# Feed-forward phases of a transformer stack: the downward product cut into eighths between the upward products, and four slots for the activated tile

**Trace summary.** The page is one execution under the profiler, slowest core; times in us unless marked ns, Lnnn a source line. Parts: engine busy times, 40 slices in busy tenths (PEclk is TensorE's granted clock), DMA queues, the critical chain, the costliest instruction groups (busy, mean ns, idle before and its releaser), DMA issues. The chain is left out here.

```text
span 1987.7 us, 36041 instructions
## 1 busy us (share of the span) xinstructions
PE 1855.6 (93%) x13584; PEld 1517.6 (76%) x13584; DVE 1102.4 (55%) x1961; ACT 1155.2 (58%) x2487; POOL 806.0 (41%) x656
## 2 busy tenths in 40 slices
PE   7999988998989999999999999999999989988885
PEld 5666666776877888888888888888888878855553
DVE  6999996887543433334333333333333355478886
ACT  6888874555226656656565656656565653255452
POOL 1000013555115544545444445444454341255664
PEclk9999998999999999999999999999999999999998
DMA  3010002001023113122232222221211110100000
GB/s 99 26 48 26 25 13 99 24 1 62 25 73 138 58 71 102 56 77 75 75 96 86 68 93 80 67 87 54 96 54 43 43 45 1 36 27 22 17 12 22
DMA packets 34810, 110.36 MB, mean 56 GB/s; under 512 B 3536, under 2 KB 12752, under 8 KB 30032
## 3 DMA queue, kind: packets, MB, share of 16 engines
q1 hardware_dynamic: 34640, 108.05, 16.0%
HBM read 101.75 MB, written 6.29 MB: 54 GB/s over the span
## 5 line engine op out<-in xcount | busy, mean ns | idle before, releaser
L1862 ACT ACTIVATE l_probs<-l_psS,l_peak 128x129 f32<-128x129 f32 x512 | 181.4, 367 | 176.5 <-DVE l_peak L1921 175.9
L1072 POOL TENSOR_TENSOR l_s_sb<-l_s_sb,l_peak 128x1024 f32<-128x1024 f32 x96 | 182.7, 1904 | 146.7 <-DVE l_peak L1174 146.5
L1811 POOL TENSOR_TENSOR l_probs<-l_probs,l_rden 128x512 f32<-128x512 f32 x128 | 133.6, 1044 | 220.5 <-DVE l_rden L1924 220.1
L1951 DVE TENSOR_TENSOR l_v<-l_psW,l_vb 128x512 f32<-128x512 f32 x128 | 88.4, 690 | 178.9 <-PE l_psW L41 178.8
L1796 POOL TENSOR_TENSOR l_w_odd<-stage,l_w_odd 128x1024 fp32r<-128x1024 f32 x48 | 114.2, 2380 | 144.7 <-ACT l_w_odd L1838 144.7
L1881 ACT ACTIVATE l_probsT<-l_psT 128x512 f32<-128x512 f32 x128 | 79.0, 617 | 155.0 <-PE l_psT L2046 155.0
L1917 DVE SCALAR_TENSOR_TENSOR l_attT<-l_psA,l_cols,l_attT 128x512 fp32r<-128x512 f32 x128 | 96.1, 751 | 130.5 <-ACT l_attT L1848 130.5
L390 DVE TENSOR_REDUCE l_peak<-l_psS 128x4 f32<-128x1024 f32 x128 | 156.2, 1220 | 12.6 <-PE l_psS L501 12.1
L2077 PEld LDWEIGHTS l_psA<-l_probsT,l_v 128*128 128x128 f32 x1024 | 126.4, 191 | 32.8 <-ACT l_probsT L1881 30.1
L1166 DVE SCALAR_TENSOR_TENSOR l_s_sb<-l_psS,l_mask 128x1024 f32<-128x1024 f32 x96 | 117.1, 1220 | 60.4 <-PE l_psS L1250 57.4
L335 ACT ACTIVATE l_probs<-l_psT 128x1024 f32<-128x1024 f32 x128 | 131.0, 1023 | 29.5 <-PE l_psT L514 22.8
(11 more groups left out here) (196 smaller groups left out, 4653.6 us busy)
## 6 DMA issues: line engine op xcount, KB each, us to landing
stage<-in_l_qkv SPq DMA_DIRECT2D x32, 1536.0 KB, 6.2
l_cT<-ctxT SPq DMA_DIRECT2D x16, 1024.0 KB, 6.5
l_raw_o<-in_l_o SPq DMA_DIRECT2D x32, 512.0 KB, 3.6
ctxT<-l_cT SPq DMA_DIRECT2D x16, 256.0 KB, 2.0
stage<-in_m_w SPq DMA_DIRECT2D x4, 1024.0 KB, 8.5
l_c_raw<-in_ctx SPq DMA_DIRECT2D x16, 128.0 KB, 2.4
l_vb<-in_l_vrows SPq DMA_DIRECT2D x8, 256.0 KB, 5.1
X<-in_x SPq DMA_DIRECT2D x1, 1792.0 KB, 9.9
```

Of the source, the lines that this page charges most:

```text
L1072: pool.tensor_tensor(s_sb[:, s % RING], s_sb[:, s % RING], peak[:, s % RING].rearrange("p (n a) -> p n a", a=1) .to_broadcast([P, UNIT, P] ...
L1811: pool.tensor_tensor(p, p, rden[:, s % 2].rearrange("p (b a) -> p b a", a=1) .to_broadcast([P, GROUP, P]), ALU.mult).then_inc(normed, 1)
L1862: ins = act.activation(probs[:, s % 2, b], psS[:, b, 0:KEYS], ACT.Exp, bias=peak[:, s % 2, b:b + 1], accum_out=den[:, s % 2, b:b + 1])
```

**Old kernel.**

- median of 3 runs: 1986.79 us (1985.03 to 1996.36)
- the profiled execution: 1989.48 us, its span 1987.7 us
- mean granted TensorE clock: 0.988
- busy in the span: PE, PEld, DVE, ACT, POOL: 93%, 76%, 55%, 58%, 41%
- first phase, first upward product to end of last downward one: 474.4 to 580.6 us
- second phase, the same: 1617.3 to 1725.9 us

**Reference program.**

```python
# layer 1 (gelu approximate=True); layer 2 the same with approximate=False
residual = hidden                                  # rows of 256
y = layer_norm(hidden, ln2_w, ln2_b)
y = jax.nn.gelu(y @ fc_w + fc_b, approximate=True) # 256 -> 1024, the upward product
y = y @ proj_w + proj_b                            # 1024 -> 256, the downward product
return residual + y
```

**Patch.** The downward product of group g - 1 is cut into eight parts of 12 matmuls (one batch, four of the eight feature tiles), and one part stands behind each upward product of group g; group 3's eight parts follow at the end. `act_out` has four slots, so ScalarE may be four tiles ahead of VectorE. The residual addition of each half group moves into VectorE's loop (half 0 behind the seventh tile of the next group, half 1 behind the first tile of the group after that), VectorE's normalisation goes behind the second tile, and what opens the next phase moves into the last group's loop.

```diff
--- before.py
+++ after.py
@@ -1310,6 +1310,8 @@
     F = 4 * D
     FT = F // P
     HALF = FT // 2
+    SLOTS = 4
+    RESIDUAL = HALF + 2
     NF, NP_ = 0, KT * F
     NW = NP_ + FT * D
     C_B, C_G, C_O = 0, FT, FT + KT
@@ -1375,7 +1377,7 @@
 
         w_proj = t.sb("w_proj", [P, 2, NW - NP_], F32R)
         hT = [ln.hT, t.sb("hT_odd", [P, 2, KT, TOK], F32R)]
-        act_out = t.sb("act_out", [P, 2, TOK])
+        act_out = t.sb("act_out", [P, SLOTS, TOK])
         y = t.sb("y", [P, 2, 2, FT, TOK], F32R)
         xb = t.sb("xb", [P, GROUP, D])
         psW = [t.bank(f"psW{i}") for i in range(2)]
@@ -1400,19 +1402,16 @@
                 pool.tensor_tensor(w_proj[:, 1, at], w_raw[:, NP_ + n * D:NP_ + (n + 1) * D],
                                    w_proj[:, 0, at].bitcast(F32), ALU.subtract).then_inc(w_lo_pool, 1)
             pool.wait_ge(cols_in, 32)
-            for g in range(NG):
-                if g > 0:
-                    if g + 1 < NG:
-                        ln.pool_rstd(pool, g + 1)
-                        pool.wait_ge(ln.s_lo, (g + 2) * KT)
-                    elif wide_next:
-                        following.pool(pool, "root")
-                    pool.wait_ge(added, 2 * g)
-                else:
-                    pool.wait_ge(ln.s_lo, 2 * KT)
+            for g in range(1, NG + 1):
+                if g + 1 < NG:
+                    ln.pool_rstd(pool, g + 1)
+                    pool.wait_ge(ln.s_lo, (g + 2) * KT)
+                elif g < NG and wide_next:
+                    following.pool(pool, "root")
+                if g > 1:
+                    pool.wait_ge(added, 2 * (g - 1))
                 for b in range(GROUP):
-                    pool.tensor_tensor(xb[:, b], X[:, g * GROUP + b:g * GROUP + b + 1, :].rearrange("p a d -> p (a d)"),
-                                       rows[:, :], ALU.add).then_inc(x_biased, 1)
+                    pool.tensor_tensor(xb[:, b], x(g - 1, b), rows[:, :], ALU.add).then_inc(x_biased, 1)
 
         @block.scalar
         def _(act):
@@ -1428,9 +1427,9 @@
                 for n in range(FT):
                     at = g * FT + n
                     act.wait_ge(fc, at + 1)
-                    if at >= 2:
-                        act.wait_ge(y_lo, at - 1)
-                    act.activation(act_out[:, n % 2], psH[n % 2][:, :], gelu, bias=cols[:, C_B + n:C_B + n + 1])\
+                    if at >= SLOTS:
+                        act.wait_ge(y_lo, at - SLOTS + 1)
+                    act.activation(act_out[:, n % SLOTS], psH[n % 2][:, :], gelu, bias=cols[:, C_B + n:C_B + n + 1])\
                         .then_inc(gelued, 1)
                     if g == 0:
                         act.wait_ge(proj_in, 16)
@@ -1438,20 +1437,22 @@
                             .then_inc(w_hi, 1)
                     if n == HALF and g + 1 < NG:
                         affine(g + 1)
+                    if g == NG - 1 and n == HALF + 1:
+                        if wide_next:
+                            act.wait_ge(ln.s_lo, NG * KT)
+                        for k in range(KT):
+                            following.act(act, f"t{k}", psW[k] if wide_next else banks[k])
+                        if wide_next:
+                            following.act(act, "round")
                 if g == 1 and not wide_next:
                     following.act(act, "split")
             if wide_next:
-                act.wait_ge(ln.s_lo, NG * KT)
-                for k in range(KT):
-                    following.act(act, f"t{k}", psW[k])
-                following.act(act, "round")
                 following.act(act, "split")
             else:
-                for n, use in enumerate(("t0", "t1", "q0", "k0")):
-                    if use == "k0":
-                        act.wait_ge(w_lo, KT)
-                        act.wait_ge(w_lo_pool, FT)
-                    following.act(act, use, banks[n % 2])
+                following.act(act, "q0", banks[0])
+                act.wait_ge(w_lo, KT)
+                act.wait_ge(w_lo_pool, FT)
+                following.act(act, "k0", banks[1])
 
         @block.vector
         def _(dve):
@@ -1461,13 +1462,12 @@
                     dve.tensor_tensor(hT[g % 2][:, 1, k], ln.full[:, k], hT[g % 2][:, 0, k].bitcast(F32), ALU.subtract)\
                         .then_inc(ln.s_lo, 1)
 
-            def residual(g):
-                dve.wait_ge(x_biased, (g + 1) * GROUP)
-                for m in range(2):
-                    dve.wait_ge(outp, g * 2 + m + 1)
-                    dve.tensor_tensor(X[:, g * GROUP + 2 * m:g * GROUP + 2 * m + 2, :],
-                                      psO[m][:, :].rearrange("p (b d) -> p b d", b=2), xb[:, 2 * m:2 * m + 2],
-                                      ALU.add).then_inc(added, 1)
+            def residual(g, m):
+                dve.wait_ge(x_biased, g * GROUP + 2 * m + 2)
+                dve.wait_ge(outp, g * 2 + m + 1)
+                dve.tensor_tensor(X[:, g * GROUP + 2 * m:g * GROUP + 2 * m + 2, :],
+                                  psO[m][:, :].rearrange("p (b d) -> p b d", b=2), xb[:, 2 * m:2 * m + 2],
+                                  ALU.add).then_inc(added, 1)
 
             for g in range(NG):
                 if g + 1 < NG:
@@ -1477,31 +1477,37 @@
                     dve.wait_ge(gelued, at + 1)
                     if n == 0 and g >= 2:
                         dve.wait_ge(outp, 2 * (g - 1))
-                    dve.tensor_copy(y[:, g % 2, 0, n], act_out[:, n % 2]).then_inc(y_hi, 1)
+                    dve.tensor_copy(y[:, g % 2, 0, n], act_out[:, n % SLOTS]).then_inc(y_hi, 1)
                     dve.wait_ge(y_hi, at + 1)
-                    dve.tensor_tensor(y[:, g % 2, 1, n], act_out[:, n % 2], y[:, g % 2, 0, n].bitcast(F32),
+                    dve.tensor_tensor(y[:, g % 2, 1, n], act_out[:, n % SLOTS], y[:, g % 2, 0, n].bitcast(F32),
                                       ALU.subtract).then_inc(y_lo, 1)
-                    if n == 0 and g + 1 < NG:
+                    if n == 0 and g >= 2:
+                        residual(g - 2, 1)
+                    if n == 1 and g + 1 < NG:
                         dve.wait_ge(ln.s_turned, (g + 1) * KT)
                         ln.dve_normalise(dve, g + 1, lambda b: x(g + 1, b))
                     if n == HALF and g + 1 < NG:
                         lo(g + 1)
-                    if wide_next and g == NG - 1 and n == 1:
-                        following.dve(dve, "statistics")
-                    if wide_next and g == NG - 1 and n == HALF + 1:
-                        dve.wait_ge(ln.s_turned, NG * KT)
-                        following.dve(dve, "normalise")
-                if g == NG - 1 and wide_next:
-                    following.dve(dve, "round")
-                    following.dve(dve, "split")
-                elif g == NG - 1:
-                    for n in range(2):
-                        following.dve(dve, f"t{n}", banks[n])
-                if g > 0:
-                    residual(g - 1)
+                    if n == RESIDUAL and g > 0:
+                        residual(g - 1, 0)
+                    if g == NG - 1 and wide_next:
+                        if n == 0:
+                            following.dve(dve, "statistics")
+                        elif n == 2:
+                            dve.wait_ge(ln.s_turned, NG * KT)
+                            following.dve(dve, "normalise")
+                        elif n == HALF + 2:
+                            following.dve(dve, "round")
+                    elif g == NG - 1 and n == HALF + 2:
+                        for k in range(KT):
+                            following.dve(dve, f"t{k}", banks[k])
                 if g == 2 and not wide_next:
                     following.dve(dve, "split")
-            residual(NG - 1)
+            residual(NG - 2, 1)
+            if wide_next:
+                following.dve(dve, "split")
+            for m in range(2):
+                residual(NG - 1, m)
 
         @block.tensor
         def _(pe):
@@ -1515,19 +1521,19 @@
                               k == 0, k == KT - 1)
                 ins.then_inc(fc, 1)
 
-            def down(g):
-                pe.wait_ge(w_lo_pool, FT)
-                pe.wait_ge(y_lo, g * FT + FT)
-                for b in range(GROUP):
-                    if b % 2 == 0 and g > 0:
-                        pe.wait_ge(added, 2 * g - 1 + b // 2)
-                    for n in range(FT):
-                        c = n * D
-                        ins = mm3(pe, psO[b // 2][:, (b % 2) * D:(b % 2 + 1) * D],
-                                  lambda s: y[:, g % 2, s, n, b * P:(b + 1) * P], lambda s: w_proj[:, s, c:c + D],
-                                  n == 0, n == FT - 1)
-                    if b % 2:
-                        ins.then_inc(outp, 1)
+            def down(g, part):
+                b, half = part // 2, part % 2
+                pe.wait_ge(w_lo_pool, (half + 1) * HALF)
```

(32 more changed lines are left out.)

**Effect.** Run time went down by 0.91%.

The changed kernel took 1972.28 us (median of 5 runs, 1969.35 to 1977.31) against 1991.67 us for the kernel before (5 runs, 1985.03 to 1996.36): a ratio of 0.9909, 95% interval 0.9887 to 0.993, so 14 to 22.5 us less; the medians lie 19.4 us apart. The profiled execution took 1977.31 us, its span 1975.5 us. The point forecast was 1969.8 us, in the range of 1962 to 1979; it was counted from a median of 1986.79 us for the kernel before (3 of these 5 runs).

What follows compares the result with a forecast made beforehand. TensorE was taken to bound both feed-forward phases, waiting inside upward stages. 18.3 + 1 - 3 = 16.3 us, rounded up to 17 for some clock, gave 1986.8 - 17 = 1969.8 us, range 1962 to 1979.

Steps and rivals of the forecast that it cites:

- groups 1 to 3: Upward stages in both phases: 9.1 us over the floor in the second, 9.2 in the first; about 18.3 us given back.
- new waits: About 1 us per phase at group 1's transposes for VectorE's backlog, 0.5 us per phase at the last block's fifth to eighth tile.
- group 0: No downward work beside it; its stages of 13.8 us lose 1.6 us each, of which the slots may return 1 in all.
- 0.7 us added for the clock: The sum of 16.3 us was rounded up to 17 for some clock.
- The floor per group: Downward block 11.5 us without a wait; upward stage some 12.2 us: 48 matmuls 11.1 us, eight transposes about 1.0 us.
- The cause of the waits: Upward stages: 1.4 us product against 1.1 us VectorE splitting plus normalisation; ScalarE waits 16.7 us for one of two slots.
- The clock: Second phase's group 1: the granted clock of 0.90 is inside the losses already counted.
- Slower by 38 us: Alternating short 512- and 256-column runs costs TensorE 0.4 us at 96 new boundaries, ending at 2007 us; slower by over 1%: 0.05.
- The next phase: Its weight splits have 13 us after the last upward product, need about 6, and were expected to be hidden.

**Why the prediction was right, and where its reasons were not.**

The time was forecast at 1969.8 us, 17 us less; it came to 1972.28 us, and the two phases are 17.1 us shorter in the traces. That the sum met the traces is in part luck, since its terms missed in opposite directions: groups 1 to 3 gave 1.9 us more than forecast and 3 us of new waits did not come, while group 0 came out 4.1 us worse, and 0.7 us added for the clock had nothing behind it. The forecast was also counted from 1986.8 us, the median of three runs of the kernel before; that of five is 1991.67 us.

**The main cause.** TensorE bounds both phases, and in the kernel before it stood still in the middle of each upward stage with a whole downward block, 11.5 us of ready work, queued behind that stage. The change puts parts of the block where it stood still. With the eighths and only two slots the phases took 97.4 and 100.2 us, to a tenth as with four, and with four slots but the block whole they took 106.3 and 107.7 us against 106.1 and 108.6 before. With nothing changed but two halves of the block set between the upward products they took 98.6 and 99.6 us. So the order of the downward work is the gain, and the slots are not.

**The floor per group: right within 0.3 us.** It was put at 12.2 us upward plus 11.5 us downward, 23.7 us. Measured, groups 1 and 2 take 23.4 us each with eighths, in both phases, and TensorE is busy without a gap, so the upward part is 11.9 us; its eight transposes take 0.79 us from start to start (1638.90 to 1639.69), where 1.0 us was put. The sum expected 18.3 us from groups 1 to 3; they gave 20.2 us, and 0.3 us in each of six groups is most of the difference. The first phase's group 2 had also been read short: its upward stage took 14.7 us (517.81 to 532.48) and not 14.5.

**The cause of the waits: wrong in part.** The prediction said that VectorE's 1.1 us of splitting per tile, with its normalisation, paces the upward stages against 1.4 us of TensorE, and that ScalarE lacked slots. In the kernel before TensorE waited for the normalised tokens (`xn`) at the transposes and for ScalarE at the eighth upward product. Groups 1 and 2 of its second phase:

```profile
1639.35 2.19 PE L621 MATMUL m_psW<-ident,xn 128*128 128x128 f32 x8 [1.94 <-DVE xn L615]
1641.19 5.62 PE L41 MATMUL m_psH<-m_hT_odd,w_shared 128*128 128x512 f32 x18
1647.79 1.67 PE L41 MATMUL m_psH<-m_hT_odd,w_shared 128*128 128x512 f32 x6 [0.98 <-ACT m_act_out L1433]
...
1667.15 1.74 PE L621 MATMUL m_psW<-ident,xn 128*128 128x128 f32 x8 [0.71 <-DVE xn L615]
...
1674.00 1.65 PE L41 MATMUL m_psH<-hT,w_shared 128*128 128x512 f32 x6 [1.01 <-ACT m_act_out L1433]
```

With VectorE's subtraction cut to an eighth of its width in the kernel before (0.23 us instead of 0.69 each), group 2's stage took 14.3 us, where it had been 14.7; the rate per tile was worth 0.4 us at most of the 2.8 us lost there. In group 3 it did count: that stage fell from 13.3 and 12.8 us to 11.8 and 12.1, and group 1's from 17.9 and 18.2 us to 16.2. Four slots with the block left whole moved the wait: in group 1 the transposes waited 3.1 us instead of 1.9. What held TensorE in groups 1 and 2 were two chains with a fixed place: statistics, root and normalisation ahead of the transposes, which in group 2 starts only behind the downward block, and ScalarE's four tiles for the next group (2.5 us) ahead of the gelu that frees the eighth product's bank. Where only two halves of the block were set, one at each of these places, groups 1 and 2 of both phases gave back 16.2 us, and 17.9 us with eighths; the phases together took 198.2 us, against 214.7 before and 197.6 with eighths.

Group 1 lost most. In the trace VectorE enters it with group 0's backlog, which is read from the rows and was not taken away by any run. The price of 1.1 us per tile (0.42 + 0.69) holds where GpSimd is idle; from 1629.70 to 1634.90 us, beside GpSimd's weight splits and additions, three tiles took 1.6 to 2.1 us each. No run took GpSimd's work out of that stretch, but in the run with the narrow subtraction GpSimd wrote zeros in group 0, and VectorE's normalisation there took 5.58 us instead of 2.23 and the stage 18.3 us instead of 13.9.

**The clock: inside the losses, as said, and now with its share.** The granted clock in group 1 of the second phase, in the kernel before (window, us, busy us of PE, PEld, DVE, ACT, POOL, PEclk, DMA share, GB/s):

```profile
1637.00:1639.00 2.00, 0.41 (x2) 0.00 (x0) 0.98 (x3) 0.69 (x1) 1.68 (x2) 1.00 0.13 52
1639.00:1641.00 2.00, 1.65 (x7) 1.10 (x8) 1.97 (x6) 0.00 (x0) 0.00 (x0) 0.87 0.00 0
1641.00:1643.00 2.00, 2.00 (x7) 1.66 (x6) 1.93 (x5) 0.69 (x1) 0.00 (x0) 0.50 0.00 0
1643.00:1645.00 2.00, 2.00 (x8) 1.59 (x7) 0.63 (x2) 0.90 (x2) 0.00 (x0) 0.78 0.00 0
```

TensorE stood waiting for 1.94 us, resumed, and then ran at 0.50, the lower of its two levels, 1.2 GHz. By an estimate from the last three windows this lost (0.13 + 0.50 + 0.22) x 2 us = 1.7 us, of the 6.3 us that group 1 took over 23.4; the 18 matmuls of 512 columns behind the transposes took 5.62 us, where the 18 at the start of the group took 4.29. The Trainium skill, "TensorE: Matmul & The Clock Gate", Part 1 on the HAM clock gate, says that an idle array is gated to half its clock; the 0.50 agrees. With the downward work in the gaps the clock stays at 1.00 throughout group 1:

```profile
1629.00:1652.50 23.50, 23.50 (x154) 21.35 (x154) 17.11 (x36) 9.34 (x15) 7.13 (x8) 1.00 0.11 38
```

**Group 0: the moved normalisation was not in the sum.** The prediction expected the slots to return 1 us in group 0 of the two phases. Four slots alone did return about 0.7 us there (13.5 us in both phases), but in the changed kernel group 0 became 3.1 us longer in the two phases together (13.95 and 13.83 to 15.44 and 15.46 us). The change also moves VectorE's normalisation behind the second tile, and group 0 has no downward work to stand in for it, so the transposes waited 0.68 and 0.41 us for it. With the normalisation alone put back behind the first tile group 0 took 13.5 us, the phases were 4.0 us shorter than the changed kernel's, and the time was 1969.55 us, a ratio of 0.9877 (0.9862 to 0.9891) to the kernel before.

**The new waits: in the wrong place.** The sum took off 3 us, for VectorE's backlog at group 1's transposes and for the last block's tiles. Neither is there: the transposes at 1638.90 us and the last block at 1702.11 us follow the work before them with no wait. Group 0 lost 3.1 us instead, which the sum did not have.

**Slower by 38 us if alternating 256 and 512 columns costs 0.4 us at a boundary: did not happen.** Twelve downward matmuls between upward products take 1.42 us from start to start (1630.45 to 1631.87), and an eighth of the old block of 11.51 us is 1.44 us.

**The next phase: as forecast.** From the last downward matmul to the next phase's first matmul there were 2.3 us before (580.57 to 582.87) and 2.4 us after (576.36 to 578.73), so its weight splits stayed hidden.

What stays open: the trace gives the four slots alone 0.7 us and the timed runs 1.4 to 6 us, and these do not meet; how much of group 1's backlog comes from GpSimd working beside VectorE; and why the part ahead of the first phase took 473.6 us in one trace and 479.0 us in another.

**What to carry to other kernels.**

When the bounding engine waits inside one stage and has a block of ready work behind it, find the instructions at which it waits and put parts of the block in front of those; in groups 1 and 2 two well placed halves gave 16.2 of the 17.9 us that eight even parts gave. Before buying buffers, look at what waits next: ScalarE's 16.7 us of waiting for a slot fell to 0.7 us with four slots, and the two phases took 214.0 us instead of 214.7. A chain that feeds the next group belongs as early as it can in the stages that have no filler work, here the first group.

**What the runs showed of the hardware.**

Switching TensorE between short runs of 512-column and 256-column matmuls, in different PSUM banks with an open accumulation in one, cost nothing: 2.82 us for 6 + 12, against 1.38 us (a quarter of 5.5 us) and 1.44 us in long runs. A wait of 1.94 us was followed by matmuls at a granted clock of 0.50, which cost about 1.7 us on top of the wait, by the estimate above. VectorE's cast of 128x512 took 0.42 us with GpSimd idle and up to 0.96 us beside it, its subtraction 0.69 us and up to 1.1 us in the kernel before, and its normalisation of four batches 1.38 us alone, 2.23 us beside GpSimd's root and weight splits, and 5.58 us beside its write of zeros.
